# Self attention: next pass's keys and queries inside the output's chain, GpSimd spreading three pairs' keys, scores ahead of values and up projection

**Trace summary.** The page is one execution under the profiler, slowest core; times in us unless marked ns, Lnnn a source line. Parts: engine busy times, 40 slices in busy tenths (PEclk is TensorE's granted clock), DMA queues, the critical chain, the costliest instruction groups (busy, mean ns, idle before and its releaser), DMA issues. The chain is left out here.

```text
span 1318.2 us, 38111 instructions
## 1 busy us (share of the span) xinstructions
PE 1137.9 (86%) x15980; PEld 773.6 (59%) x15980; DVE 918.8 (70%) x1742; ACT 747.0 (57%) x1029; POOL 828.4 (63%) x1227
## 2 busy tenths in 40 slices
PE   3888757999999999999999999998666987879774
PEld 1555434566666666666666666665433846457472
DVE  6777774777877777787877787877276375673732
ACT  1434342677777777777777777776522535344351
POOL 2433738887878787878888787851038294572830
PEclk9988866999999999999999999999987988989987
DMA  7200022232313233223223232211000000000000
GB/s 172 73 2 1 1 71 95 89 105 73 121 63 119 73 102 92 95 84 103 91 84 110 72 118 69 88 42 38 16 2 2 1 1 9 0 9 1 8 2 7
DMA packets 70407, 76.01 MB, mean 58 GB/s; under 512 B 21308, under 2 KB 64956, under 8 KB 70108
## 3 DMA queue, kind: packets, MB, share of 16 engines
q1 hardware_dynamic: 70236, 73.57, 17.7%
HBM read 32.89 MB, written 0.92 MB: 26 GB/s over the span
## 5 line engine op out<-in xcount | busy, mean ns | idle before, releaser
L924 DVE TENSOR_REDUCE tops_sb<-ps_b 112x2 f32<-112x1000 f32 x384 | 460.6, 1199 | 157.6 <-PE ps_b L774 154.7
L870 ACT ACTIVATE probs_sb<-ps_a 128x896 f32<-128x896 f32 x352 | 322.6, 917 | 117.5 <-PE ps_a L755 117.5
L746 PE MATMUL ps_d<-probs_sb,values_sb 128*32 128x112 f32 x6144 | 226.8, 265 | 1.0 <-ACT probs_sb L870 1.0
L774 PE MATMUL ps_b<-keys_sb,queries_sb 64*112 64x500 f16 x768 | 164.5, 419 | 17.5 <-DVE tops_sb L924 10.6
L217 POOL TENSOR_SCALAR context_sb<-context_sb,ln_sb 125x128 f32<-125x128 f32 x384 | 166.3, 450 | 7.6 <-POOL ln_sb L235 7.5
L746 PEld LDWEIGHTS ps_d<-probs_sb,values_sb 128*32 128x32 f32 x6144 | 134.1, 109 | 40.2 <-issue 6.7
L755 PEld LDWEIGHTS ps_a<-queries_sb,keys_sb 64*128 64x128 f16 x3072 | 124.6, 102 | 49.7 <-ACT probs_sb L870 9.0
L755 PE MATMUL ps_a<-queries_sb,keys_sb 64*128 64x112 f16 x3072 | 140.3, 209 | 6.2 <-ACT probs_sb L870 6.0
L802 PE MATMUL ps_c<-xs_t_sb,w_kv_sb 128*128 128x200 f32 (+1 forms) x384 | 127.3, 430 | 0.0
L811 PE MATMUL ps_c<-w_kv_sb,xs_t_sb 128*128 128x128 f32 x768 | 120.5, 294 | 5.2 <-ACT k_rows_sb L887 5.2
L689 POOL TENSOR_TENSOR k_split_sb<-k_rows_sb,k_split_sb 128x500 f16<-128x500 f32 x96 | 108.8, 1134 | 8.0
(11 more groups left out here) (255 smaller groups left out, 1875.5 us busy)
## 6 DMA issues: line engine op xcount, KB each, us to landing
keys_sb<-k_split_sb SPq DMA_DIRECT2D x288, 125.0 KB, 2.5
context_sb<-in_ctx SPq DMA_DIRECT2D x32, 750.0 KB
queries_sb<-q_split_sb SPq DMA_DIRECT2D x24, 112.0 KB, 5.7
keys_sb<-in_ones SPq DMA_DIRECT2D x3, 375.0 KB, 4.7
w_qk_sb<-in_w_qkv SPq DMA_DIRECT2D x1, 1024.0 KB, 11.2
queries_sb<-shift_sb SPq DMA_DIRECT2D x64, 1.8 KB
x_all_sb<-in_x SPq DMA_DIRECT2D x2, 448.0 KB
queries_sb<-in_zeros SPq DMA_DIRECT2D x8, 112.0 KB, 5.4
```

What stands on the lines that cost most here:

```text
L746: last = nc.tensor.matmul(o_bank[32 * (g % 4):32 * (g % 4) + 32, 112 * (g // 4):112 * (g // 4) + 112], values[r][:, k, g, :], probs[k % 2] ...
L774: last = nc.tensor.matmul(ps_b[0:2 * T, 512 * e:512 * e + 500], queries_of(b + d, e, g), keys[(r + d) % 3][64 * e:64 * e + 64, g, 500 * u: ...
L870: nc.scalar.activation(probs[s % 2][:].rearrange("p (e n) -> p e n", e=2), halves(ps_a[:, :]), ACT.Exp).then_inc(Q["probs_ready"], 1)
L924: nc.vector.tensor_reduce(tops[(b + d) % 2][:, :, n // 3, n % 3], ps_b[0:2 * T, :].rearrange("p (e n) -> p e n", e=2)[:, :, 0:500], axis=A ...
```

**Starting point.**

| | us |
|---|---|
| median of 3 runs | 1321.84 (1319.62 to 1321.85) |
| the profiled execution, its own time | 1320.03 |
| its span | 1318.2 |
| busy in the span: PE, DVE, GpSimd, ACT | 1137.9, 918.8, 828.4, 747.0 |
| four passes of self attention, from 25.3 on | 32.0, 34.1, 34.1, 37.7 (with the last rows) |

**Task.**

```python
x = _layernorm(tgt, ln1_g, ln1_b)
q, k, v = (_heads(t) for t in jnp.split(x @ sa_wqkv, 3, axis=-1))
wei = jnp.einsum('bhtd,bhsd->bhts', q, k) * C ** (-0.5)
wei = jax.nn.softmax(where(causal and not padded, wei, NEG_INF), axis=-1)
result = tgt + _merge(jnp.einsum('bhts,bhsd->bhtd', wei, v)) @ sa_wproj + sa_bproj
...   # cross attention from result over 1500 context rows: most of the kernel's time
h = jax.nn.relu(_layernorm(tgt, ln3_g, ln3_b) @ ff_w1 + ff_b1)
result = result + (h @ ff_w2 + ff_b2)
```

**Patch.** xn_now and its copy are dropped: the PE reads xn. o0 and o0_t get memory of their own, so that q0 and k0 can be written earlier. The next pass's keys are projected (into bank 5) behind the last values matmul, its queries (bank 4) behind the transposes of o0; ACT copies them out beside o0_t. DVE spreads only pair 0, GpSimd pairs 1, 2 and 3. The two additions of the projected output move, but for the last pass, into the next pass behind DVE's spread, with a new semaphore sa_read: DVE waits for it before it goes on, and the second up projection (bank 3) waits for it too. On the PE the scores of pairs 0 and 1 stand ahead of the v projection, the up projections (now banks 2 and 3) stand behind the scores of pairs 2 and 3, two and two. On ACT two relus go ahead of the first exponential and two behind it; on DVE v_wide goes behind the second pair's maximum. What is computed is the same.

The diff, with 12 columns of indentation taken off:

```diff
-xn_now = sb1("xn_now", [128, 2, U * 128])
...
-o0, o0_t = q0, k0
+o0 = sb1("o0", [128, U * 128])
+o0_t = sb1("o0_t", [128, U * 128])
...
-NL = U + 2 + 2 + 1
+NL = U + 2 + 2
@@ -340,45 +340,65 @@
...
+        def keys_made(i):
+            nc.tensor.matmul(banks[5], w_qkv0[:, 128:256], xn[:, i, 0, :], start=True, stop=True
+                             ).then_inc(S["k_done"], 1)
+        def queries_made(i):
+            nc.tensor.matmul(banks[4], w_qkv0[:, 0:128], xn[:, i, 0, :], start=True, stop=True
+                             ).then_inc(S["q_done"], 1)
+        def scores0(i, u):
+            wait = waiter1(pe, i)
+            if u == 0:
+                wait("q0_ready")
+                wait("k_ready")
+            else:
+                wait("k_later", u)
+            if u >= 2:
+                wait("s0_max", u - 1)
+            ps = (ps_a, ps_c)[u % 2]
+            for b2 in range(2):
+                for half in range(2):
+                    rows = slice(64 * half, 64 * half + 64)
...
+            last.then_inc(S["s0_done"], 1)
+        def up(i, j):
+            wait = waiter1(pe, i)
+            if j >= 2:
+                wait("up_ready", j - 1)
+            if j == 1 and i > 0:
+                pe.wait_ge(S["sa_read"], i)
+            nc.tensor.matmul(banks[2 + j % 2], w_up0[:, 128 * j:128 * j + 128], xn[:, i, 1, :], start=True,
+                             stop=True).then_inc(S["up_done"], 1)
+        keys_made(0)
+        queries_made(0)
         for i in range(NIT):
             wait = waiter1(pe, i)
-            wait("xn_ready")
-            xn1, xn3 = xn_now[:, 0, :], xn_now[:, 1, :]
-            nc.tensor.matmul(banks[1], w_qkv0[:, 0:128], xn1, start=True, stop=True)
-            nc.tensor.matmul(banks[2], w_qkv0[:, 128:256], xn1, start=True, stop=True
-                             ).then_inc(S["qk_done"], 1)
+            scores0(i, 0)
+            scores0(i, 1)
...
-                                            xn1[:, 64 * n:64 * n + 64], w_qkv0[:, 256:384],
+                                            xn[:, i, 0, 64 * n:64 * n + 64], w_qkv0[:, 256:384],
...
-            for j in range(4):
-                if j >= 2:
-                    wait("up_ready", j - 1)
-                nc.tensor.matmul(banks[4 + j % 2], w_up0[:, 128 * j:128 * j + 128], xn3, start=True,
-                                 stop=True).then_inc(S["up_done"], 1)
-            wait("q0_ready")
-            for u in range(U):
-                if u < 2:
-                    wait("k_ready", u + 1)
-                else:
-                    wait("k_later", u - 1)
...
-                if u == 1:
-                    wait("up_ready", 4)
-                ps = (ps_a, ps_c)[u % 2]
...
-                last.then_inc(S["s0_done"], 1)
+            scores0(i, 2)
+            up(i, 0)
+            up(i, 1)
+            scores0(i, 3)
+            up(i, 2)
+            up(i, 3)
+            wait("up_ready", 4)
             wait("v_ready")
...
             values0(pe, i, U - 1).then_inc(S["o0_done"], 1)
+            if i + 1 < NIT:
+                wait("s0_max", U)
+                keys_made(i + 1)
             wait("o0_ready")
             for u in range(U):
                 last = nc.tensor.transpose(banks[1][:, 128 * u:128 * u + 128], o0[:, 128 * u:128 * u + 128], ident)
             last.then_inc(S["o0t_done"], 1)
+            if i + 1 < NIT:
+                queries_made(i + 1)
...
-        act.wait_ge(A["xn1_ready"], NIT)
-        act.wait_ge(A["xn3_ready"], NIT)
+        def keys_out(i):
+            act.wait_ge(S["k_done"], i + 1)
+            nc.scalar.copy(k0[:], banks[5]).then_inc(S["k0_ready"], 1)
+        def queries_out(i):
+            act.wait_ge(S["q_done"], i + 1)
+            nc.scalar.mul(q0[:], banks[4], float(C) ** -0.5).then_inc(S["q0_ready"], 1)
         for i in range(NIT):
             wait = waiter1(act, i)
-            nc.scalar.copy(xn_now[:], xn[:, i, :, :]).then_inc(S["xn_ready"], 1)
-            wait("qk_done")
-            nc.scalar.copy(k0[:], banks[2]).then_inc(S["k0_ready"], 1)
-            nc.scalar.mul(q0[:], banks[1], float(C) ** -0.5).then_inc(S["q0_ready"], 1)
-            for j in range(4):
...
-                nc.scalar.activation(up0[:, j, :], banks[4 + j % 2], ACT.Relu,
+                nc.scalar.activation(up0[:, j, :], banks[2 + j % 2], ACT.Relu,
                                      bias=b_up0[:, j:j + 1]).then_inc(S["up_ready"], 1)
+            if i == 0:
+                keys_out(0)
+                queries_out(0)
+            up(0)
+            up(1)
             for step in range(U + 2):
                 if step < U:
                     wait("s0_ready", step + 1)
                     nc.scalar.activation(s0[step][:], s0[step][:], ACT.Exp).then_inc(S["e0_ready"], 1)
+                if step == 0:
+                    up(2)
+                    up(3)
...
                                    banks[3 + 4 * part].rearrange("p (c t) -> p c t", c=4)).then_inc(S["et_ready"], 1)
+            if i + 1 < NIT:
+                keys_out(i + 1)
             wait("o0t_done")
             nc.scalar.copy(o0_t[:], banks[1]).then_inc(S["o0t_ready"], 1)
+            if i + 1 < NIT:
+                queries_out(i + 1)
...
-            for u in (2, 3):
+            for u in range(1, U):
...
+            def rows_done(i):
+                x4 = x_all[:, U * i:U * i + U, :]
+                r4 = r1[:, U * i:U * i + U, :]
+                ve.wait_ge(S["sa_done"], i + 1)
+                ve.wait_ge(S["down_read"], i + 2)
+                nc.vector.tensor_tensor(r4, banks[3].rearrange("p (u c) -> p u c", u=U), r4, ALU.add)
+                nc.vector.tensor_tensor(x4, banks[3].rearrange("p (u c) -> p u c", u=U), x4, ALU.add
+                                        ).then_inc(S["sa_read"], 1)
+                ve.wait_ge(S["sa_read"], i + 1)
             wait("k0_ready")
-            for u in (0, 1):
-                for b2 in range(2):
-                    ins = nc.vector.tensor_tensor(
...
-                ins.then_inc(S["k_ready"], 1)
-            wait("v_done")
-            nc.vector.tensor_tensor(v_wide[:].rearrange("p n c h d -> p (n c) h d"),
-                                    ps_d[:, :].rearrange("p (n h d) -> p n h d", h=2, d=D0),
-                                    own_half.unsqueeze(1).unsqueeze(3).broadcast_to([128, 16 * U, 2, D0]),
-                                    ALU.mult).then_inc(S["v_ready"], 1)
+            for b2 in range(2):
+                ins = nc.vector.tensor_tensor(
+                    k_wide[0][:, b2, :, :],
+                    k0[:, 64 * b2:64 * b2 + 64].unsqueeze(1).broadcast_to([128, H0 // 2, TP]),
+                    own_head.unsqueeze(2).broadcast_to([128, H0 // 2, TP]), ALU.mult)
+            ins.then_inc(S["k_ready"], 1)
+            if i > 0:
+                rows_done(i - 1)
             for u in range(U):
                 wait("s0_done", u + 1)
...
                 nc.vector.reduce_max(s_max[:, u, :], s0[u][:], AX.X).then_inc(S["s0_max"], 1)
+                if u == 1:
+                    wait("v_done")
+                    nc.vector.tensor_tensor(v_wide[:].rearrange("p n c h d -> p (n c) h d"),
+                                            ps_d[:, :].rearrange("p (n h d) -> p n h d", h=2, d=D0),
+                                            own_half.unsqueeze(1).unsqueeze(3).broadcast_to([128, 16 * U, 2, D0]),
+                                            ALU.mult).then_inc(S["v_ready"], 1)
...
-            wait("sa_done")
-            ve.wait_ge(S["down_read"], i + 2)
-            nc.vector.tensor_tensor(r4, banks[3].rearrange("p (u c) -> p u c", u=U), r4, ALU.add)
-            link(nc.vector.tensor_tensor(x4, banks[3].rearrange("p (u c) -> p u c", u=U), x4, ALU.add))
+            if i == NIT - 1:
+                rows_done(i)
```

More of the change, by code:

```diff
@@ L265, in program @@
             NIT = NPAIR // U
-            per1 = dict(k_ready=2, k_later=2, s0_done=U, s0_max=U, s0_ready=U, e0_ready=U, et_done=2 * U, et_ready=2 * U,
+            per1 = dict(k_later=U - 1, s0_done=U, s0_max=U, s0_ready=U, e0_ready=U, et_done=2 * U, et_ready=2 * U,
                         up_done=4, up_ready=4, pv0_done=U - 1)
-            names = ["xn_ready", "qk_done", "v_done", "q0_ready", "k0_ready", "v_ready", "down_read",
+            names = ["k_done", "q_done", "k_ready", "sa_read", "v_done", "q0_ready", "k0_ready", "v_ready", "down_read",
                      "o0_done", "o0_ready", "o0t_done", "o0t_ready", "sa_done", "down_done", *per1]
@@ L342, in _ @@
                     pe.wait_ge(loaded, n_loads)
+                    def keys_made(i):
[17 more added lines that the diff above has]
+                                rows = slice(64 * half, 64 * half + 64)
+                                last = nc.tensor.matmul(ps[64 * b2:64 * b2 + 64, 512 * half:512 * half + 512],
+                                                        q0[rows, 128 * u + 64 * b2:128 * u + 64 * b2 + 64],
```

(31 more changed lines are left out.)

5 lines of the change are left out of this document (1 added, 4 removed).

**Effect.** Faster: a run takes 1.2% less time than it did.

| | before | after |
|---|---|---|
| median, us | 1320.92 (4 runs, 1319.62 to 1321.85) | 1305.87 (4 runs, 1302.12 to 1307.84) |
| ratio, 95% interval | | 0.9884 [0.9865, 0.9904] |
| profiled execution, its span | 1320.03, 1318.2 | 1302.12, 1300.3 |
| T of the four passes (end of the last values matmul) | 55.36, 89.43, 123.54, 157.67 | 57.95, 84.71, 111.48, 138.25 |
| next stage begins | 185.27 | 165.27 |

What follows compares the result with a forecast made beforehand. Bound: a chain changing engine, single file after T, neither PE nor DVE full. Three seams at 6.5 us save 19.5, pass 0 costs 2.8: 16.7 saved, 1303.3 profiled, 1305.1 against the median; forecast 1304.5, range 1300 to 1311.

Steps and rivals of the forecast that it cites:

- rival B: Seam: DVE wins the spread's first turn, projection at high clock; 0.8 to 1.3 a seam, 1300.5 to 1302; chance 0.15.
- projecting inside the output's chain: After T: keys end at T + 1.0, k0 stands at T + 1.6, the output's projection starts at T + 2.5.
- The spread: Key spread after k0: DVE's two instructions for pair 0 take 3.0 us beside GpSimd, k_wide[0] at T + 4.7.
- The projection at the low clock (2.06): Output projection in the seam: takes 2.06 us at low clock, so the attention's output stands at T + 4.6.
- Order on the PE: Within a pass: first mask addition at T + 6.1, down projection at T + 15.35 instead of T + 21.3.
- ACT's order: Within a pass: two relus ahead of the first exponential, two behind; no cost, at most 0.2 us.
- the 8.64: End of a pass: from the first transposes to the next T, 8.64 us, unchanged; new T at 27.6.
- Pass 0: First pass: early k0 gains nothing, slow first scores; T at 58.2 instead of 55.36, cost 2.8 us.
- Cover: Behind the passes: GpSimd's idle 21.66 us before the next stage stays, and no load can end the stage.
- Rival A: After T: clock stays low until scores 1; 1 to 1.7 us a seam, 1307.5 to 1309.5; chance 0.17.
- C: Low clock from scores 2 to the down projection's end: 9.0 us a pass, period 36.6, total 1332; chance 0.03.
- D: First stage not shortened, its end held by GpSimd's batch 0 or a load; 1320 to 1322; chance 0.02.

Runs made afterwards that it cites:

- proj_late: The changed kernel with keys and queries, and their copies, back behind the output's projection; median 1318.04 us, 3.2 less than before.
- order_only: The kernel before with only the new order of work on PE, ACT and DVE; median 1332.43 us, 11.2 more than before.
- old_order: The changed kernel with the old order of work in a pass (v projection and ups ahead of scores); median 1309.71 us, 14.0 less than before.
- before_filled: The kernel before with two unused 512-wide matmuls filling PE gaps after T in the first three passes; median 1322.38 us, 1.1 more than before.

**Why the prediction was right.**

The total came out as forecast and the chain that the forecast describes is the one that was shortened. But the period is 26.77, outside the forecast's 27.2 to 28.3: per seam the result is rival B's, 0.8 better. That the total nevertheless lies in the forecast's range, and not at B's 1300.5 to 1302, is luck.

- *What bounds a pass, and projecting inside the output's chain*: right. Keys end at T + 1.06 and k0 stands at T + 1.7, within 0.1 of the forecast; the output's projection starts 0.3 earlier than forecast. proj_late shows that 14 of the 20 us are lost without it.
- *The spread*: forecast 3.0 with bounds of 1.4 and 3.0, measured 2.14. The mechanism, turns between DVE and GpSimd, is right; what I took over from before, that GpSimd has the first turn, did not hold: DVE was 0.05 us ahead. What set that lead is not shown; it is the same in every seam of after. This is rival B's first half.
- *The projection at the low clock (2.06)*: wrong. I took the row of before for a kernel whose order of work is another; it took 1.16, and the output stands at T + 3.4 instead of 4.6. Rival B's second half. Both together set the first mask addition at T + 5.2 instead of 6.1. These are the terms that were mis-sized: 0.9 a seam, some 2.6 in all.
- *Order on the PE, from the mask addition to the down projection*: 9.25 forecast, 9.34 measured; ACT's order cost nothing, as said, and the 8.64 stayed. Period 26.8 against 27.6. The gain of a seam is 7.3, not 6.5.
- *Pass 0*: forecast cost 2.8, measured 2.6, with the low clock in the first scores as said.
- *Cover*: GpSimd's idle time ahead of the next stage is 21.88 (21.66 before), as forecast. Behind the last T the stage is 0.6 shorter (27.02 against 27.60), which I had not counted: DVE starts the last layer norm's statistics 0.15 instead of 0.50 us behind the row additions, and the first queries of cross attention take 2.33 for 2.56. Sum: 22.0 - 2.6 + 0.6 = 20.0.
- *What stands behind is untouched*: true of the code, false of the time. The second layer took 2.1 more in this execution and 5.1 more in the next. That was not in the sum. In the traced execution it turned a stage gain 3.3 above the forecast into a total of 1302.12, 1.2 under the 1303.3 of the sum. The median is 1.4 above the 1304.5, since two of the other three executions took over 1307; they have no trace. Timed again, the same kernel was 18.0 under before and not 15.1.
- Rival A fell (clock 1.00 in the passes), and so did C (period 26.77 against 36.6) and D (next stage at 165.27, ahead of 173).

**What to carry to other kernels.**

Where a loop's pass ends in a chain that changes engine at each step, start the next pass's first chain inside it, on the engine that is about to wait; put first what the next pass's first eviction needs. The order of the rest of the pass only paid once that seam was short (nothing per pass in order_only, 5.7 us in old_order). Judge the PE's clock over the whole pass: filling one gap moved the fall further on and left the mean at 0.90; it was 1.00 in all passes only in the kernels with no gap over 0.8 us, though single passes with longer gaps had it too. A duration taken from a row at the low clock is a guess for a kernel in which the work around it moves. And read a change's gain stage by stage: here a stage that nobody touched moved by up to 5 us.

**What was not expected of the hardware.**

- The first turn at a contended pair of DVE and GpSimd instructions falls to the one that starts first: DVE 0.05 us ahead took 2.14 for two spreads, 0.02 behind 3.02. All steady seams of the 14 traces in which both start on the same k0 agree (5.04 against 5.91 for four). The turns don't always alternate: in pass 0 of order_only DVE, 0.03 ahead, made all four in 2.48, while GpSimd's first took 3.35.
- before_filled's down projection took 5.18 us, where it takes 3.84 at the high clock and took 4.46 in before behind the same gap of 2.52: the fall's place moved by a few us with what ran ahead.
- The second layer's length ranged from 366.8 to 372.0 us over 14 traces with identical code, in step with its mean granted clock (0.88 to 0.84).
